# The second layer's two products with the high hidden values become one of 512 columns, and VectorE adds the two halves

**Trace summary.** How to read it: one execution, slowest core, us unless ns; L and a number is a source line. 1 busy time by engine, 2 the same in 40 slices (tenths; PEclk the granted TensorE clock), 3 DMA queues, 4 the chain that set the end, 5 groups by cost and what they waited for, 6 DMA issues and landing times.

```text
span 514.5 us, 8823 instructions
## 1 busy us (share of the span) xinstructions
PE 439.1 (85%) x3118; PEld 346.8 (67%) x3118; DVE 394.5 (77%) x704; ACT 306.1 (60%) x471; POOL 183.7 (36%) x193
## 2 busy tenths in 40 slices
PE   4798999898989897842089999999999999999993
PEld 3344545454545453521089999999999999999992
DVE  3747888898988888967468886888778887787950
ACT  4446657464646533311368777777777787777850
POOL 6591343444544534346002401424023142231411
PEclk9989999999999999995589999999999999999998
DMA  6364031121211011121597495885859848597300
GB/s 183 105 214 136 2 103 53 52 78 56 72 43 43 32 52 43 41 82 63 192 343 251 146 317 197 277 260 177 289 185 305 272 149 275 194 329 237 116 22 20
DMA packets 56331, 77.26 MB, mean 150 GB/s; under 512 B 9162, under 2 KB 47179, under 8 KB 56288
## 3 DMA queue, kind: packets, MB, share of 16 engines
q1 hardware_dynamic: 52272, 65.51, 39.4%
q0 software_dynamic: 4016, 11.20, 6.1%
HBM read 65.50 MB, written 11.77 MB: 150 GB/s over the span
## 4 chain that ended last, share of the span: by engine, by line
PE 36%; DVE 7%; ACT 4%; DMA 2%; issue 1%; SPq 0%; POOL 0%; ACTq 0%; POOLq 0%
PE O L1440 14%; PE S L1407 9%; PE T L1407 8%; PE S L1420 4%; DVE w_l L1314 3%; ACT w_h L1263 3%; DVE h_l L1333 2%; DMA w_raw<-W 2%; PE X L1391 1%; DVE xeT_l L1338 1%; ACT h_h L1286 1%; DVE o L1347 1%; POOL out L1246 0%; SPq L286 0%; SPq L287 0%
## 5 line engine op out<-in xcount | busy, mean ns | idle before, releaser
L1246 POOL DMA_INDIRECT out<-o,o_idx x39 | 64.4, 1651 | 199.3 <-DVE o L1347 159.1
L1440 PE MATMUL O<-w_h,h_h 128*128 128x256 f32 x312 | 91.3, 293 | 1.1 <-DVE h_l L1333 1.1
L1440 PE MATMUL O<-w_l,h_h 128*128 128x256 f32 x312 | 88.1, 283 | 0.0
L1440 PE MATMUL O<-w_h,h_l 128*128 128x256 f32 x312 | 88.1, 283 | 0.0
L1440 PEld LDWEIGHTS O<-w_h,h_h 128*128 128x128 f32 x312 | 59.6, 191 | 1.6 <-issue 1.3
L1440 PEld LDWEIGHTS O<-w_l,h_h 128*128 128x128 f32 x312 | 59.7, 191 | 0.3
L1440 PEld LDWEIGHTS O<-w_h,h_l 128*128 128x128 f32 x312 | 59.6, 191 | 0.0
L1319 DVE TENSOR_TENSOR w_l<-w_raw,w_h 128x2048 fp32r<-128x2048 f32 x23 | 52.7, 2291 | 8.0 <-ACT w_h L1268 7.9
L731 DVE TENSOR_REDUCE smax<-S 128x8 f32<-128x512 f32 x64 | 41.3, 686 | 22.0 <-PE S L1002 22.0
L741 DVE RECIPROCAL rden<-den 128x512 f32<-128x512 f32 x16 | 53.6, 3349 | 0.8
L1314 DVE TENSOR_TENSOR w_l<-w_raw,w_h 128x2048 fp32r<-128x2048 f32 (+1 forms) x24 | 52.6, 2196 | 0.2 <-ACT w_h L1263 0.2
(11 more groups left out here) (212 smaller groups left out, 1086.3 us busy)
## 6 DMA issues: line engine op xcount, KB each, us to landing
w_raw<-W SPq DMA_DIRECT2D x46, 1024.0 KB, 7.6
g<-bins SPq DMA_DIRECT2D x16, 260.0 KB, 2.7
xt<-x SPq DMA_DIRECT2D x8, 512.0 KB, 3.6
pay<-x SPq DMA_DIRECT2D x8, 512.0 KB, 3.6
bins<-padding POOLq DMA_DIRECT2D x2, 1170.0 KB, 6.2
mi<-mask SPq DMA_DIRECT2D x8, 128.0 KB, 3.9
miT<-maskT SPq DMA_DIRECT2D x8, 128.0 KB, 4.4
g<-bins SPq DMA_DIRECT2D x7, 130.0 KB, 7.5
```

The source lines that it names most:

```text
L1246: pool.indirect_dma_start(out=out_rows, out_offset=bass.IndirectOffsetOnAxis(ap=o_idx[b.h][:, t:t + 1], axis=0), in_=o_sb[b.h][:, t, :], i ...
L1440: mm = pe.matmul(O[t][:, 0:H], hh[b.h][:, f, z], ww[b.h][:, f, :], start=(f == 0 and n == 0), stop=(f == FC - 1 and n == 2))
```

**Old kernel.**

| | before |
|---|---|
| time, median of 3 runs | 516.25 us (516.09 to 516.66) |
| the profiled execution | 516.21 us, its span 514.5 us |
| TensorE busy | 439.1 us, 85% of the span |
| VectorE busy | 394.5 us, 77% |
| ScalarE busy | 306.1 us, 60% |
| the chain that ended last, TensorE's line of the second layer | 14% of the span |

**Task.**

```python
x = x + jnp.tanh(g_xattn[0]) * _L0_xattn_ref(_layernorm(x, axis=-1), ...)
x = x + jnp.tanh(g_ffn[0]) * _L0_ffn_ref(_layernorm(x, axis=-1), ...)

# in _L0_ffn_ref: x is [4096, 256], W1[e] is [256, 1024], W2[e] is [1024, 256]
for e in range(n_experts):
    mask = (max_ind == e)[:, None].astype(x.dtype)
    y = jax.nn.gelu(x @ W1[e], approximate=False) @ W2[e]
    out = out + mask * y
out = out * max_prob
```

**Modification.** The high and low parts of the second weights share one tile, side by side for each chunk of 128 hidden values. For each chunk, one product of the high hidden values with all 512 columns fills both halves of the bank, and the low hidden values are multiplied with the 256 high columns into the first half. The output takes two passes of VectorE, the second of which waits for the first.

```diff
-        w2_h = [sb(f"w2_h{i}", [P, FC, H], f32r) for i in range(2)]
-        w2_l = [sb(f"w2_l{i}", [P, FC, H], f32r) for i in range(2)]
+        w2_hl = [sb(f"w2_hl{i}", [P, FC, 2, H], f32r) for i in range(2)]
...
-                    act.copy(w2_h[a.h][:], w2_raw[a.h][:]).then_inc(s["w2_hi"], 1)
+                    act.copy(w2_hl[a.h][:, :, 0, :], w2_raw[a.h][:]).then_inc(s["w2_hi"], 1)
...
-                    dve.tensor_tensor(w2_l[a.h][:], w2_raw[a.h][:], w2_h[a.h][:].bitcast(f32), ALU.subtract)\
+                    dve.tensor_tensor(w2_hl[a.h][:, :, 1, :], w2_raw[a.h][:], w2_hl[a.h][:, :, 0, :].bitcast(f32), ALU.subtract)\
...
                     dve.wait_ge(s["y_done"], b.v0 + t + 1)
+                    dve.scalar_tensor_tensor(o_sb[b.h][:, t, :], O[t][:, H:2 * H], g[:, t, C_COEF:C_COEF + 1],
+                                             g[:, t, 0:H], ALU.mult, ALU.add).then_inc(s["o_part"], 1)
+                    dve.wait_ge(s["o_part"], b.v0 + t + 1)
                     dve.scalar_tensor_tensor(o_sb[b.h][:, t, :], O[t][:, 0:H], g[:, t, C_COEF:C_COEF + 1],
-                                             g[:, t, 0:H], ALU.mult, ALU.add).then_inc(s["o_ready"], 1)
+                                             o_sb[b.h][:, t, :], ALU.mult, ALU.add).then_inc(s["o_ready"], 1)
...
-                        for n, (hh, ww) in enumerate(((h_h, w2_h), (h_h, w2_l), (h_l, w2_h))):
-                            mm = pe.matmul(O[t][:, 0:H], hh[b.h][:, f, z], ww[b.h][:, f, :],
-                                           start=(f == 0 and n == 0), stop=(f == FC - 1 and n == 2))
+                        pe.matmul(O[t][:], h_h[b.h][:, f, z], w2_hl[b.h][:, f].rearrange("p n c -> p (n c)"),
+                                  start=(f == 0), stop=False, skip_group_check=True)
+                        mm = pe.matmul(O[t][:, 0:H], h_l[b.h][:, f, z], w2_hl[b.h][:, f, 0, :],
+                                       start=False, stop=(f == FC - 1), skip_group_check=True)
```

More of the change, by code:

```diff
@@ L266, in build @@
             "w1_hi", "w1_ready", "w2_hi", "w2_ready", "xe_ready", "xeT_done", "xeT_hi", "xeT_ready",
-            "l1_done", "gelu_done", "hT_done", "h_hi", "h_ready", "y_done", "o_ready",
+            "l1_done", "gelu_done", "hT_done", "h_hi", "h_ready", "y_done", "o_part", "o_ready",
         )}
```

**Predicted.** The second layer was taken to run at TensorE's pace, with no TensorE saving and VectorE's added passes partly on the chain: 516.25 + 3.7 + 0.5 + 0.6 = 521.0 us, range 518.6 to 523.2 us.

**Effect.** Change in run time: +1.1%.

| | before | with the change |
|---|---|---|
| time, median | 516.45 us (516.09 to 517.75, 4 runs) | 523.35 us (520.89 to 524.69, 4 runs) |
| ratio | | 1.011, 95% interval 1.0087 to 1.0133 |
| the profiled execution, its span | 516.21 us, 514.5 us | 523.83 us, 522.1 us |
| TensorE busy | 439.1 us | 440.8 us |
| VectorE busy | 394.5 us | 411.0 us |

The change makes the kernel slower by 1.1%. This ratio and its interval are an estimate from all runs; the ratio of the two medians alone is 1.013. Two of 17 later executions of the kernel before took 884 and 1107 us, far from all others, and enter no median, ratio or spread in this document. 312 weight loads fewer leave TensorE's busy time where it was, and VectorE is busy 16.5 us longer.

The account below looks back on a forecast made before the run.

Parts of the forecast that it names:

- one added pass of VectorE on the chain: Second output of the single tile's step: the added pass shows in full, 7 x 0.53 = 3.7 us.
- the change drops 312 weight loads and saves nothing: TensorE's second layer: a chunk costs 0.36 us before and after, as twice the columns take twice the time; gain zero.
- The prediction's own rival: Second layer: 0.015 us for each of 312 dropped loads gains TensorE 4.7 us, ending near 516.3 us; within 0.2% got 6%.
- VectorE's other 32 passes: Full steps: two added passes against 0.50 us idle delay hidden low parts, 0.1 us in each of 7 rounds, 0.6 us.
- The last output: Last output before the kernel's end: its second VectorE pass adds 0.5 us.

**Why the prediction was right, and where its steps missed.**

The prediction was 521.0 us, slower, with a range of 518.6 to 523.2 us. Measured were 523.35 us, just above the range, while the kernel before stood at 516.45 us beside it; the ratio of 1.011 on the 516.25 us that the prediction started from is 521.9 us.

**The main cause: one added pass of VectorE on the chain in each round of three tiles (two full, one single).** In the step of a single tile, VectorE does the hidden values' low parts, then the second output of the tile before, then the next first weights' low parts and the rows' low part, and TensorE's next first layer waits for the last of these. A round is counted from one single tile's hidden low parts to the next one's. That output took 0.39 us of the chain and takes 0.90 us with two passes, the second waiting for the first. The prediction reckoned 0.53 us a round. With just these 7 of the 39 added passes taken out of the changed kernel, a round fell from 32.13 to 31.60 us, and with just these 7 added to the wide product it rose from 31.35 to 31.86 us. Of the 0.56 us that the round lost in all, they make 0.51 to 0.53 us; two other effects nearly cancel.

**The step that failed: "the change drops 312 weight loads and saves nothing".** It argued that a wide product costs exactly two narrow ones, and took 0.24 us for a product of 512 columns from a row of the chain, 12 of them in 2.90 us. But that row holds 0.33 us from the first product's start to the second's, and ends with the end of the last product, 0.39 us behind its start. From start to start the same products come closer; TensorE's timeline of the kernel before:

```profile
408.57 0.40 PE L1420 MATMUL S<-w_h,xeT_l 128*128 128x512 f32 x1
...
410.65 0.39 PE L1420 MATMUL S<-w_h,xeT_l 128*128 128x512 f32 x1
```

The second is nine products behind the first: (410.65 - 408.57) / 9 = 0.231 us. So the trace of before already showed a product of 512 columns cheaper than two of 256. The second layer shows the same in the chain of each kernel at full clock. Before, ten chunks of three products (start, duration, what):

```profile
269.45 3.59 PE O L1440 x30
273.04 2.88 PE S L1407 x24
```

With the change, ten chunks from 272.81 us on, of which the first and the last:

```profile
272.81 0.23 PE O L1441
273.04 0.12 PE O L1443
...
275.99 0.23 PE O L1441
276.22 0.12 PE O L1443
276.34 0.72 PE S L1409 x6
```

Ten chunks take 3.59 us and 276.34 - 272.81 = 3.53 us, so the width saves 0.006 us a chunk. With the wide product and one pass at every output (the low weights' half left out of the output) a round took 31.35 us against 31.57 us before, and the kernel 0.3% less (ratio 0.9968, 0.9944 to 0.9991). With three narrow products put back into the changed kernel, a round rose by 0.22 us, from 32.13 to 32.36 us. Not all 40 chunks of a round make this: the chain crosses 24 of them, 24 x 0.006 = 0.14 us. The other 16 stand in the single tile's step ahead of TensorE's wait for VectorE, and what they save goes into that wait, which grew from 4.0 to 4.7 us in all with the wide product alone. Another 0.04 us comes from VectorE's two hidden low parts on the chain, which take 1.34 us in every kernel with the wide product and 1.38 us in those without; why is not shown. That makes 0.18 of the 0.21 us that a round gained. The prediction's own rival, a cost of changing weights that the wide product saves once, had the sign right, but 0.006 us is less than half of the 0.015 us that it was given, and no run tells whether the saving is the weight load's or the product's. The Trainium skill's page "TensorE: Matmul & The Clock Gate", section "Back-to-back issue gap", gives an isolated gap of N/2.4 + 2.5 ns; by that, one product fewer saves 2.5 ns a chunk, an estimate from that page. The traces agree in sign and show over twice as much.

**The mis-sized term: VectorE's other 32 passes.** By the prediction, the second passes at all outputs but the seven would use up idle time in the full tiles' steps and push the hidden low parts close to TensorE's need, 0.1 us a round. With two passes at these 32 outputs and one at the seven a round took 31.60 us, with one pass at every output 31.35 us; so they cost 0.25 us. The trace shows most of it in one place, the full tile behind a single one: VectorE has no idle time there at all, comes another 0.5 us late to the first hidden low part, and TensorE starts the second layer 6.07 us after the first layer's start where it took 5.86 us. The same 6.06 to 6.07 us stand in the three kernels with both passes in the full steps (the change, the change with three narrow products, the change without the seven passes), and 5.86 us in those without. The last output, which nothing hides, took two passes of 0.49 to 0.50 us where it took one: 0.52 us more, as the prediction had it with 0.5 us.

**The sum.** Six rounds cost 3.4 us and the part behind them 1.0 us, 4.3 us or 0.8%, against 4.8 us predicted: two misses, of 1.5 us of gain left out and 1.0 us of cost too small, offset each other. The ratios were 1.011 and, repeated, 1.0099, so 0.8 to 1.4 us are left, and 2.6 us by the medians of the first comparison. The traces' 0.8% lies within the interval of the repeat (0.7 to 1.3%) and just below that of the first (0.9 to 1.3%). In the profiled executions what is left is larger, 3.3 and 2.7 us, and lies ahead of the first round, in a part whose code the change leaves alone but for the first tiles. It isn't settled. In the first trace with the change, ScalarE waited 3.56 us for the first tile's second weights where it waited 2.67 us before, TensorE then stood idle for 2.11 us where it had stood for 1.08 us, and its clock fell. The windows from 266 us with the change (TensorE, its weight loads, VectorE, ScalarE, GpSimd busy; granted clock, DMA share, GB/s):

```profile
266.00:268.00 2.00, 0.36 (x4) 0.15 (x2) 2.00 (x2) 1.97 (x4) 0.00 (x0) 1.00 0.98 325
268.00:270.00 2.00, 1.53 (x7) 1.38 (x8) 2.00 (x5) 1.92 (x4) 0.00 (x0) 0.79 0.98 264
270.00:272.00 2.00, 2.00 (x8) 1.71 (x8) 0.81 (x2) 0.00 (x0) 0.00 (x0) 0.50 0.78 258
```

and before, over the last of these:

```profile
270.00:272.00 2.00, 2.00 (x19) 2.00 (x18) 1.25 (x4) 2.00 (x3) 0.00 (x0) 1.00 0.98 359
```

A granted clock of 0.50 is 1.2 GHz: 8 products, wide and narrow, in 2 us, where the kernel before did 19 narrow ones at 2.4 GHz. The first tile's second layer took 276.34 - 268.47 = 7.87 us against 6.42 us, 1.45 us of the 3.3 us. The wide product with the seven passes alone shows the same pattern: ScalarE waited 3.57 us, TensorE stood idle for 2.06 us, and the clock fell to 0.50. But with the changed kernel profiled a second time the clock stayed at 1.00 through that stretch and the rounds still began 2.7 us later than before; there the attention stage itself had ended 3.1 us later (ScalarE's table load between the stages at 253.94 us, against 250.80 us). Of the six traces of kernels with some part of the change, that load came at 251.17 to 253.94 us; in both traces of the kernel before it came at 250.80 us. On the other side, 27 further runs of the kernel before spread from 515.1 to 520.6 us, so its time varies as well, though no trace shows where. Whether the change makes a late start more frequent was not shown.

**What to carry to other kernels.**

- An added operation costs what its place costs. Seven passes of 0.5 us cost as much as they last, and 32 of the same passes cost half as much as the seven together. Look for the engine's order around the wait that ends last, and count the passes there.
- Idle time of an engine is to be read step by step. VectorE was idle for 23% of the span, and in the step behind each single tile it was not idle at all up to the hidden low parts that TensorE needs.
- A pace is read from start to start within a run of equal products, not from a row of the chain divided by its count: the row's first and last product made 0.24 us out of 0.231 us here, which was the whole saving.
- Merging two products with the same stationary operand saves little where weight loads are hidden (here 0.006 us of 0.36 us a chunk), so what it adds elsewhere has to be off the chain.

**What the runs showed of the hardware.**

- A pass of VectorE that waits for the pass before it starts 0.51 us behind that one's start; an operation of another kind that doesn't wait starts 0.40 us behind (first pass 128x256 f32 in both).
- At the full granted clock, a product of 512 columns in f32r with one of 256 behind it takes 0.353 us, three of 256 take 0.359 us, and products of 512 columns alone follow each other every 0.231 us.
- In the first tile's step TensorE stood idle for 2.11 us in one trace and 2.06 us in another, and the granted clock was 0.50 in one of the next 2 us windows of work. In the six other traces it stood idle there for 0.45 to 1.08 us, and the clock stayed at 1.00.
